# Row statistics of 13 of 16 batches moved from VectorE to GpSimd in an attention and mixture-of-experts kernel

## The edit

GpSimd, at the end of each odd step 1 to 25, takes the sum and the sum of squares of the input rows of batches 3 to 15: it squares the 128x512 rows, folds them and their squares in halves by additions (512, 256, ... 1 columns, each addition waiting for the one before), and works out mean, variance and reciprocal deviation with small instructions. VectorE's `bn_stats` and `bn_aggr` for these batches are dropped, and GpSimd's deviation in the even step too. Both normalisations of GpSimd become an addition of the negative mean and a multiplication, where a subtraction of the mean and a multiplication stood.

```diff
--- before.py
+++ after.py
@@ -223,6 +223,12 @@
         mean_var2 = sb("mean_var2", [P, 2])
         var_eps2 = sb("var_eps2", [P, 1])
         rstd2 = sb("rstd2", [P, 1])
+        neg_mean = [sb(f"neg_mean{i}", [P, 1]) for i in range(2)]
+        neg_mean2 = sb("neg_mean2", [P, 1])
+        halves = sb("halves", [P, 2, D // 2])
+        mean_square = sb("mean_square", [P, 1])
+        sums = sb("sums", [P, 2])
+        var_x = sb("var_x", [P, 1])
 
 
         x_in, k_in = ([y_all[:, b * D:(b + 1) * D] for b in (B - n, B - n + 1)] for n in (2, 4))
@@ -267,6 +273,8 @@
         ot_done, rc_done, norm_done = sem("ot_done"), sem("rc_done"), sem("norm_done")
         back_done, scaled_done, y_done = sem("back_done"), sem("scaled_done"), sem("y_done")
         bn2_done, mv2_done, ve2_done, rstd2_done, yn_done = (sem(n) for n in ("bn2_done", "mv2_done", "ve2_done", "rstd2_done", "yn_done"))
+        summed, sum_done, ms_done, vx_done = (sem(n) for n in ("summed", "sum_done", "ms_done", "vx_done"))
+        nm_done, nm2_done = sem("nm_done"), sem("nm2_done")
         ynt_done, yn32_done, ynhi_done, ynlo_done = (sem(n) for n in ("ynt_done", "yn32_done", "ynhi_done", "ynlo_done"))
 
 
@@ -484,6 +492,40 @@
                 pool.wait_ge(ve_done, b + 1)
                 pool.tensor_tensor(rstd[j][:, :], var_eps[:, :], expo[:, :], ALU.pow).then_inc(rstd_done, 1)
 
+            def negative_mean(b, j):
+                pool.tensor_scalar(neg_mean[j][:, :], mean_var[j][:, 0:1], -1.0, 1.0, ALU.mult, ALU.mult).then_inc(nm_done, 1)
+
+            def statistics_by_halves(b, j, n):
+
+                pool.wait_ge(x_loaded[j], 16 * n + 16)
+                pool.sem_inc(pool_waited, 1)
+                pool.wait_ge(q_lo_done, b - 1)
+                at = 10 * (b - 3)
+                half = D // 2
+                pool.tensor_tensor(xn[j][:, :], x_in[j], x_in[j], ALU.mult).then_inc(summed, 1)
+                pool.tensor_tensor(halves[:, 0, :], x_in[j][:, 0:half], x_in[j][:, half:D], ALU.add).then_inc(summed, 1)
+                pool.wait_ge(summed, at + 2)
+                pool.tensor_tensor(halves[:, 1, :], xn[j][:, 0:half], xn[j][:, half:D], ALU.add).then_inc(summed, 1)
+                for i in range(7):
+                    half //= 2
+                    pool.wait_ge(summed, at + 3 + i)
+                    pool.tensor_tensor(halves[:, :, 0:half], halves[:, :, 0:half], halves[:, :, half:2 * half],
+                                       ALU.add).then_inc(summed, 1)
+                pool.wait_ge(summed, at + 10)
+                both = halves[:, :, 0:2]
+                pool.tensor_tensor(sums[:, :], both[:, :, 0], both[:, :, 1], ALU.add).then_inc(sum_done, 1)
+                pool.wait_ge(sum_done, b - 2)
+                pool.sem_inc(pool_waited, 1)
+                pool.tensor_scalar(neg_mean[j][:, :], sums[:, 0:1], -1.0 / D, 1.0, ALU.mult, ALU.mult).then_inc(nm_done, 1)
+                pool.tensor_scalar(var_eps[:, :], sums[:, 1:2], 1.0 / D, EPS, ALU.mult, ALU.add).then_inc(ve_done, 1)
+                pool.wait_ge(nm_done, b - 1)
+                pool.tensor_tensor(mean_square[:, :], neg_mean[j][:, :], neg_mean[j][:, :], ALU.mult).then_inc(ms_done, 1)
+                pool.wait_ge(ms_done, b - 2)
+                pool.wait_ge(ve_done, b + 1)
+                pool.tensor_tensor(var_x[:, :], var_eps[:, :], mean_square[:, :], ALU.subtract).then_inc(vx_done, 1)
+                pool.wait_ge(vx_done, b - 2)
+                pool.tensor_tensor(rstd[j][:, :], var_x[:, :], expo[:, :], ALU.pow).then_inc(rstd_done, 1)
+
             def prepare(b, j, n, s):
 
 
@@ -495,11 +537,14 @@
                 pool.sem_inc(pool_waited, 1)
                 pool.tensor_copy(k_hi[j], k_in[j]).then_inc(k_hi_done, 1)
                 lower_keys(b, j)
-                deviation(b, j)
+                if s.known() and s.g == 0:
+                    deviation(b, j)
+                    negative_mean(b, j)
                 pool.wait_ge(rstd_done, b + 1)
+                pool.wait_ge(nm_done, b - 1)
                 pool.sem_inc(pool_waited, 1)
-                pool.tensor_scalar(xn[j][:, :], x_in[j], mean_var[j][:, 0:1], rstd[j][:, 0:1],
-                                   ALU.subtract, ALU.mult).then_inc(xn_done, 1)
+                pool.tensor_scalar(xn[j][:, :], x_in[j], neg_mean[j][:, 0:1], rstd[j][:, 0:1],
+                                   ALU.add, ALU.mult).then_inc(xn_done, 1)
                 if has_back(s):
                     residual_of(s)
                 pool.wait_ge(xn_done, b + 1)
@@ -540,13 +585,15 @@
                 pool.tensor_tensor(rstd2[:, :], var_eps2[:, :], expo[:, :], ALU.pow).then_inc(rstd2_done, 1)
 
             def normed(b, j):
+                pool.tensor_scalar(neg_mean2[:, :], mean_var2[:, 0:1], -1.0, 1.0, ALU.mult, ALU.mult).then_inc(nm2_done, 1)
                 pool.wait_ge(rstd2_done, b + 1)
+                pool.wait_ge(nm2_done, b + 1)
                 if not (isinstance(b, int) and b == 0):
                     pool.wait_ge(ynt_done, b)
                     pool.wait_ge(yn_stored, 16 * b)
                 pool.sem_inc(pool_waited, 1)
-                pool.tensor_scalar(yn[:, :], x_res[j][:, :], mean_var2[:, 0:1], rstd2[:, 0:1],
-                                   ALU.subtract, ALU.mult).then_inc(yn_done, 1)
+                pool.tensor_scalar(yn[:, :], x_res[j][:, :], neg_mean2[:, 0:1], rstd2[:, 0:1],
+                                   ALU.add, ALU.mult).then_inc(yn_done, 1)
 
             def split_yn(b):
                 at = bass.ds(b * TOK, TOK)
@@ -592,6 +639,8 @@
                 if has_late(s):
                     reciprocal_deviation(batch_late(s))
                     normed(batch_late(s), 1 if s.q == 1 else 0)
+                if s.q % 2 == 1 and s.before(NG - 5):
+                    statistics_by_halves(2 * s.r + 3 + s.q // 2, (s.q // 2 + 1) % 2, s.r + 1 + s.q // 2)
                 if s.known() and s.g >= NG - 3 and s.g < NG - 1:
                     lower_weights(2 * (s.g - NG + 3))
 
@@ -764,16 +813,10 @@
                     unit(1, 1, 4)
                     unit(1, 1, 5)
                 first = s.known() and g == 0
-                if prepared(s) and not first:
-                    statistics(q // 2, s.r + 1)
                 if has_late(s):
                     last_statistics(batch_late(s), x_res[1 if q == 1 else 0][:, :], y_done, batch_late(s) + 1)
                 if s.before(NG - 1):
                     unit(q1, g + 1, 6)
-                if prepared(s) and not first:
-                    dve.wait_ge(bn_done, 2 * s.r + q // 2 + 3)
-                    dve.sem_inc(dve_waited, 1)
-                    first_variance(2 * s.r + q // 2 + 2, q // 2)
                 if has_late(s):
                     dve.wait_ge(bn2_done, batch_late(s) + 1)
                     dve.sem_inc(dve_waited, 1)
```

## What the kernel has to compute

```python
def _layernorm(x, axis=-1, eps=1e-05):
    m = jnp.mean(x, axis=axis, keepdims=True)
    v = jnp.var(x, axis=axis, keepdims=True)
    return (x - m) / jnp.sqrt(v + eps)

def xattn(q, k, v):          # q (b, d, m) = (16, 128, 512), 8 heads of 16 rows
    qh = q.reshape(b * h, d // h, m)
    kh = k.reshape(b * h, d // h, -1)
    vh = v.reshape(b * h, c // h, -1)
    qk = jnp.einsum('bdm,bdn->bmn', qh, kh) * scale
    sm = jax.nn.softmax(qk, axis=-1)
    ret = jnp.einsum('bmn,bcn->bcm', sm, vh)
    return ret.reshape(b, c, m)

x = x + jnp.tanh(g_xattn[0]) * xattn(_layernorm(x), ctx, ctx)
x = x + jnp.tanh(g_ffn[0]) * ffn(_layernorm(x))   # router, top 4 of 16 experts, shared expert
```

## The kernel as it stood

| what | us |
|---|---|
| median of three runs | 1125.79 (1125.78 to 1126.53) |
| span of the profiled execution | 1121.9 |
| its own busy times: TensorE, VectorE, ScalarE, GpSimd | 1092.6, 813.8, 529.6, 602.8 |
| 155.00 to 178.00 us of it: TensorE, VectorE, ScalarE, GpSimd busy | 23.00, 21.84, 20.30, 13.95 |
| GpSimd copy of 128x512, mean of one (L496, L508, L555) | 0.61 |
| GpSimd 128x1 power, mean of one (L485) | 0.56 in the attention steps |
| GpSimd 128x1 addition, mean of one (L483) | 0.19 in the attention steps |
| VectorE `bn_aggr`, mean of one (L715) | 0.173 |

### Profiler output for the unedited kernel

One profiled execution on the slowest core, in us unless ns is written; L12 is line 12 of the kernel. 1 busy time (PEld: TensorE's weight loads), 2 busy tenths in 40 slices (PEclk: granted clock), 3 DMA queues, 4 the chain that ended last, 5 costly groups with the idle time before them and its releaser, 6 DMA issues.

```text
span 1121.9 us, 21456 instructions
## 1 busy us (share of the span) xinstructions
PE 1092.6 (97%) x5718; PEld 736.8 (66%) x5719; DVE 813.8 (73%) x1164; ACT 529.6 (47%) x1055; POOL 602.8 (54%) x595
## 2 busy tenths in 40 slices
PE   2999999999999999999999999999999999999998
PEld 1344444444444448887888878888888888878887
DVE  5899999999999328653445576767676666649887
ACT  1588888888888731111111144444444444421110
POOL 3246565656563413057658357665845756148762
PEclk9999999999999999999999999999999999999999
DMA  8677777787776029934555267667676675433665
GB/s 218 178 195 201 234 207 214 199 242 206 208 211 170 30 86 409 375 131 162 188 197 183 93 194 223 189 189 223 186 224 181 188 222 178 140 105 102 182 196 186
DMA packets 138864, 214.34 MB, mean 191 GB/s; under 512 B 16192, under 2 KB 61760, under 8 KB 138816
## 3 DMA queue, kind: packets, MB, share of 16 engines
q1 hardware_dynamic: 108062, 131.11, 39.8%
q0 software_dynamic: 18016, 61.88, 17.4%
q10 hardware_dynamic: 12738, 20.76, 5.5%
HBM read 117.48 MB, written 91.75 MB: 187 GB/s over the span
## 4 chain that ended last, share of the span: by engine, by line
PE 63%; DVE 0%; ACT 0%; issue 0%
PE score_ps L144 21%; PE score_ps L1753 19%; PE d_ps L1779 10%; PE d_ps L1710 8%; PE o_ps L1710 3%; PE d_ps L1767 1%; PE o_ps L1767 1%; PE o_ps L1662 0%; PE o_ps L1665 0%; DVE y_all L1516 0%; PE score_ps L1674 0%; DVE hid L1613 0%; PE o_ps L1682 0%; DVE th L1608 0%; PE o_ps L1681 0%; ACT th L1369 0%
## 5 line engine op out<-in xcount | busy, mean ns | idle before, releaser
L732 DVE TENSOR_REDUCE maxima<-score_ps 128x2 f32<-128x1024 f32 x256 | 302.3, 1217 | 24.0 <-PE score_ps L846 23.5
L679 ACT ACTIVATE probs<-sb_ps 128x512 f32<-128x512 f32 x512 | 270.1, 594 | 52.8 <-PE sb_ps L873 52.5
L144 PE MATMUL score_ps<-yn_t,w_split 128*128 128x512 f32 x1056 | 254.6, 397 | 0.0
L1753 PE MATMUL score_ps<-w_split,x_split 128*128 x948 | 246.9, 398 | 0.0
L144 PEld LDWEIGHTS score_ps<-yn_t,w_split 128*128 128x128 f32 x1056 | 197.0, 188 | 51.9 <-issue 5.6
L1753 PEld LDWEIGHTS score_ps<-w_split,x_split 128*128 128x128 f32 x948 | 172.1, 188 | 32.5
L846 PE MATMUL score_ps<-places,q_stack 48*128 48x512 f32 x512 | 165.3, 478 | 22.4 <-DMA q_stack<-q_dram 17.3
L873 PE MATMUL sb_ps<-q_stack,places 50*128 50x512 f32 x512 | 172.1, 442 | 0.8 <-ACT probs L679 0.7
L1211 POOL CAST w_split<-w_raw 128x1024 fp32r<-128x1024 f32 x63 | 67.3, 1069 | 177.2 <-POOLq L1311 107.3
L1216 POOL TENSOR_TENSOR w_split<-w_raw,w_split 128x1024 fp32r<-128x1024 f32 x63 | 152.7, 2423 | 4.1
L884 PE MATMUL o_ps<-probs,v_t 128*17 128x512 f32 x1024 | 136.5, 605 | 0.0
(11 more groups left out here) (156 smaller groups left out, 1217.3 us busy)
## 6 DMA issues: line engine op xcount, KB each, us to landing
xs_dram<-zero SPq DMA_DIRECT2D x1, 20224.0 KB, 58.6
res_dram<-stage ACTq DMA_DIRECT2D x79, 256.0 KB, 2.4
places<-k_dram SPq DMA_DIRECT2D x64, 192.0 KB, 3.4
q_stack<-q_dram SPq DMA_DIRECT2D x64, 192.0 KB, 4.0
stage<-xs_dram SPq DMA_DIRECT2D x160, 64.0 KB, 2.3
h_split<-xs_dram SPq DMA_DIRECT2D x156, 64.0 KB, 2.3
w_raw<-in_L_ffn_w_gate_dram POOLq DMA_DIRECT2D x16, 512.0 KB, 4.3
w_raw<-in_L_ffn_w_up_dram POOLq DMA_DIRECT2D x16, 512.0 KB, 6.6
```

Of the source, the lines that this page charges most:

```text
L144: mm = pe.matmul(dst[i], w[:, k, f * P:(f + 1) * P], self.yn_t[:, b, k, t * self.SPAN:(t + 1) * self.SPAN], start=(k == 0 and n == 0), sto ...
L679: act.activation(probs_of(s.q, c)[:, head(j)[2], :], sb_ps[:, bank_of_score(s, e), :], ACT.Exp, scale=SCALE).then_inc(exp_done, 1)
L732: dve.tensor_reduce(maxima[q % 2][:, :].rearrange("p (h u) -> p u h", u=8)[:, u, :], sa_ps[:, pair_of_unit(q, g, u), :, :], AX_X, ALU.max) ...
L1753: mm = pe.matmul(gu_ps[j], x_split[j][:, b, k, :], w_split[:, bass.ds(at + (a * 3 * ex.PIECE + k * 2 * FE), 2 * FE)], start=(n == 0), stop ...
```

## Timing with the edit

Run time went up by 8.8%.

The changed kernel takes 1224.53 us (1223.92 to 1226.98), the kernel before in the same comparison 1125.78 us: a ratio of 1.088 (95% interval 1.0865 to 1.0894), 98.8 us slower. The span of the profiled execution is 1222.7 us against 1121.9 us.

A forecast was written before the change was run, and what follows sets the result against it. It took VectorE (21.84 of 23.00 us busy) as the limit in attention, ScalarE (20.30) close behind. Late maxima stall TensorE: 13 pairs x 4.2 = 55 us, less a few, +50: 1175 us, range 1148 to 1193.

The forecast's parts named there:

- the direction: Sign of the whole change: slower 0.88, same 0.03, faster 0.09.
- The chain of halves and its lateness: GpSimd's odd step: new statistics take about 7.6 us after the rows land, making the split of the maxima 5.8 us late.
- VectorE as the limit: Attention steps: VectorE nearest to full, ScalarE close behind; lighter VectorE saves at most 11 us, some 7 expected.
- The few us that the forecast took off its stalls for a lighter VectorE: Attention part: 55 us of stalls, less a few us at the ends and from the lighter VectorE, gives +50.
- the strongest way to the faster side: GpSimd's halving chain under 4 us, split of the maxima in time, VectorE's saving shows: about 1118 us; faster 0.09.
- The cost of one stall: TensorE in each even step: stands still 4 to 4.7 us for the split maxima; 13 pairs x 4.2 = 55 us.
- A faster normalisation changes nothing: GpSimd's normalisation: being faster gains nothing, since the chain starts when the rows land.

## Afterwards

### Why the prediction had the direction and the late split right and the cost of a stall wrong

The main cause of the 98.8 us is the place of the new statistics on GpSimd: they wait for rows that land late in the odd step, and stand ahead of the split of the maxima that TensorE needs in the middle of the next step. TensorE pays for that twice: it waits 56.6 us in all, and behind each wait its matmuls run at a lower clock, so that the same 5718 matmuls keep it busy 44.5 us longer. With the statistics back on VectorE and all else of the change kept, the kernel took 1124.7 us, ratio 0.9989 (0.9974 to 1.0004) to the kernel before. With the same instructions on GpSimd placed behind the splits it took 1143.1 us, which takes back 81 of the 99 us.

**The chain of halves and its lateness: right.** The forecast gave 4.46 us from the odd split of the maxima to the load of the rows, 2.7 to their landing, 7.6 for the chain, 2.1 for the split of the output rows, 16.9 in all. The trace after has 4.36, 3.0, 7.6 and 2.0, in all 17.0; the average of the 13 pairs is 16.69 where 11.13 stood. So the even split is 5.6 us late, and TensorE waits for it 13 times, 4.35 us on average and 4.8 at most. The straight line between an addition of 128x1 (0.19 us) and one of 128x512 (1.28) priced the folds well: a 128x256 addition took 0.73 us, the seven folds 2.87 us together. Only the squares were priced too high, 1.28 us where they took 1.04.

**VectorE as the limit: wrong, and worth nothing.** The forecast read VectorE's 21.84 of 23.00 us busy as the limit and expected about 7 us from taking 0.86 us of statistics off it in each of 13 even steps. With the statistics of these batches taken by no engine the kernel took 1124.9 us, ratio 0.9997 (0.9987 to 1.0007). The row to read was TensorE's: 23.00 of 23.00 us busy, with 21.84 for VectorE. The few us that the forecast took off its stalls for a lighter VectorE were not there either. VectorE's idle time for scores rose from 10.7 to 16.9 us (60 to 300 us of the span) and the pair of steps stayed at 22.2 us. This also closes the strongest way to the faster side, a chain so short that VectorE's saving shows: even one that took no time would have won nothing.

**The cost of one stall: the term that was mis-sized.** The forecast charged 4.2 us for a pair, the wait and no more, and came to +50 us. Measured are 7.6 us for a pair. The wait itself was sized well, 4.35 us on average, 56.6 us in all where 55 were forecast. The missing part stands in the half pair behind the wait: 13.17 us on average, where 11.10 stood. After the wait of 4.7 us TensorE's granted clock is 0.52 for 9.8 us, its lower level of 1.2 GHz nearly throughout, though it has work all that time, and eight matmuls by the values take 1.91 us there in place of 1.05. With matmuls of 3.74 us put into each wait of the changed kernel, results never read, the time fell to 1201.0 us, by 23.5. The half pair behind such a wait then took 10.04 us in one pair where the clock was granted in full, and 12.98 us in the next, where it was 0.74; the clock stayed full in seven of the 13 pairs. It is not that VectorE and ScalarE start again with empty queues: they did so there too, and the half was still shorter than the 11.1 us of before. Had every pair come down to 10.04, an estimate from these stretches, the clock alone would be (13.17 - 10.04) x 13 = 41 us of the 98.8, close to the 44.5 us that TensorE is busy longer, and the rest, some 58 us, close to the wait of 56.6. Of these 41 us the run with the filled waits shows 23.5; the others are worked out, not shown.

The Trainium skill, "TensorE: Matmul & The Clock Gate", Part 1, has this as a rule: the throttled state is the default and activity releases it. By that rule a stall is paid as idle time and again as slow matmuls behind it; the trace agrees, with the clock at 0.52 behind the wait and 1.00 in the same steps before the change.

**"A faster normalisation changes nothing": right.** GpSimd's normalisation fell from 2.08 to 0.77 us, and the kernel with that part of the change alone was no faster that could be measured.

**What stays open.** With the folds behind the splits some 18 us remained. VectorE then stood still 16.5 us in all, in twelve waits (60 to 340 us), for a residual that the folds had pushed back, and TensorE 11.6 us for VectorE's maxima, for which it had not waited before. But with the residual moved ahead of the keys too, the kernel was no faster (1148.7 us, its executions from 1144.0 to 1154.2): that wait went, GpSimd's even step filled 11.56 us with no pause above 0.2 us where the step has 11.1, and in the longest execution TensorE waited 13.6 us for the transfer of the maxima (60 to 340 us). How much of this last remainder is GpSimd's full step and how much the order on SyncE's queue was not separated. It is not contention for VectorE: the maxima took 1218 ns in both of these kernels and 1216 in the kernel before (60 to 340 us). Open is also what decides whether the clock falls behind a filled wait: the idle time left there does not, as 1.23 us of it had a clock of 1.00 behind it and 1.09 us had 0.74.

### What to carry to other kernels

Before work is taken off a busy engine, look for the engine that has no idle time at all in those steps: here TensorE's 23.00 of 23.00 us, not VectorE's 21.84. Work moved to a half-idle engine has to fit where it is put, not on average: ask when its input lands and what the engine's program order has behind it, and add it up to the consumer's deadline. And where a new wait of some microseconds falls on TensorE, look at the granted clock behind waits and price the matmuls that follow at the lower level as well; here that made 4.35 us of waiting for each pair into 7.6 us of lost time.

### What the runs showed of the hardware that was not expected

- GpSimd's `tensor_scalar` with subtraction and multiplication over 128x512 took 2.08 us, the same with addition and multiplication 0.77 us. The Trainium skill, "GPSIMD Engine Reference", section 3.1, gives 769 ns as measured for 512 elements in its best case, a tight loop without branches that depend on data; the faster form agrees (770 ns).
- GpSimd's multiplication of a 128x512 tile with itself took 1.04 us, an addition or subtraction of two tiles of that size 1.28 us.
- More work on TensorE made a kernel faster: 16 fp32 matmuls of 128x128 in each of 13 waits took 23.5 us off, as the granted clock stayed at 1.00 behind seven of these waits where it had been 0.63 to 0.85 behind all 13.
